# Turning attention probabilities by DMA transposes instead of TensorE transposes, in a two-block graph network

### What is the reference?

```python
h = relu(layernorm(x))
x = x + digcn(h, adj)                 # two layers; graph attention by adj, then layernorm and relu
h = relu(layernorm(x))
q, k, v = heads(h @ Wq.T), heads(h @ Wk.T), heads(h @ Wv.T + bv)      # 12 heads of 32
a = einsum('bnhd,bmhd->bhnm', q, k) * 384 ** -0.5 + adj[:, None]
a = softmax(where(all(a == 0, -1), -inf, a))                          # 128 x 128 a head
x = x + einsum('bhnm,bmhd->bnhd', nan_to_num(a), v) @ Wo.T + bo
```

### What does the change do?

The probabilities are no longer turned by TensorE. The exponential's bias gets 14 ln 2 added (a small VectorE operation for each r), so that `prob` comes out scaled by 2^14. ScalarE copies it to an f16 high half in the same layout, GpSimd subtracts to get the low half, and the SP queue turns each half of each r by a DMA transpose of 128x384 f16, SBUF to SBUF: eight a graph, the high half of an r ahead of its low half, the r in the order 3, 1, 0, 2. `pT` has one buffer, so a transpose waits until the previous graph was weighed. The pipeline becomes one graph deeper: probabilities are made for t-3 and weighed for t-4 (g4). PSUM banks are assigned anew, and the order in every engine's `step` is new.

```diff
@@ semaphores and tiles
+LOG_P_SCALE = 14 * math.log(2.0)
+    def turned(self):
+        return self.at(32, 32)
-        pT_hi = sb("pT_hi", [128, C, R, 128], F16)
-        pT_lo = sb("pT_lo", [128, C, R, 128], F16)
+        shifted_top = sb("shifted_top", [128, R, C])
+        prob_hl = sb("prob_hl", [128, R, 2, C, 128], F16)
+        pT = sb("pT", [128, R, 2, C, 128], F16)
@@ sync
+            def turn_probs(r, g):
+                ready = sp.to_reg(g.done()) if g.in_loop() else g.done()
+                if g.back(1).begun():
+                    read = sp.to_reg(g.back(1).done()) if g.in_loop() else g.back(1).done()
+                    sp.wait_ge(consts_made, 11)
+                    sp.wait_ge(pv_done, read)
+                else:
+                    sp.wait_ge(consts_made, 11)
+                sp.wait_ge(prob_hi_made[r], ready)
+                sp.dma_start_transpose(pT[:, r, 0], prob_hl[:, r, 0].rearrange("p c m -> p (c m)")
+                                       ).then_inc(probs_turned[r], 16)
+                sp.wait_ge(consts_made, 11)
+                sp.wait_ge(prob_lo_made[r], ready)
+                sp.dma_start_transpose(pT[:, r, 1], prob_hl[:, r, 1].rearrange("p c m -> p (c m)")
+                                       ).then_inc(probs_turned[r], 16)
...
                 if g3.exists():
-                    store(g3)
+                    turn_probs(3, g3)
+                    turn_probs(1, g3)
+                    turn_probs(0, g3)
+                    turn_probs(2, g3)
+                if g4.exists():
+                    store(g4)
@@ gpsimd
+            def probs_lo(r, g):
+                pool.wait_ge(prob_hi_made[r], g.done())
+                if g.back(1).begun():
+                    pool.wait_ge(probs_turned[r], g.back(1).turned())
+                pool.tensor_tensor(prob_hl[:, r, 1], prob[:, r], prob_hl[:, r, 0],
+                                  ALU.subtract).then_inc(prob_lo_made[r], 1)
@@ scalar
             def head_exps(r, g):
-                act.wait_ge(score_made[r], g.done())
+                act.wait_ge(top_shifted[r], g.done())
                 if g.back(1).begun():
-                    for b in {0: (0,), 1: (0, 1), 2: (1, 2), 3: (2,)}[r]:
-                        act.wait_ge(pT_done[b], g.back(1).done())
+                    act.wait_ge(prob_lo_made[r], g.back(1).done())
...
-            def probs_hi(b, g):
-                act.wait_ge(pT_done[b], g.done())
-                if g.back(1).begun():
-                    act.wait_ge(pv_done, g.back(1).done())
-                act.activation(pT_hi[:, b], pT_ps[b][:, :].rearrange("p (a n) -> p a n", a=R), ACT.Copy,
-                               scale=P_SCALE).then_inc(pT_hi_made[b], 1)
+            def probs_hi(r, g):
+                act.wait_ge(prob_made[r], g.done())
+                if g.back(1).begun():
+                    act.wait_ge(probs_turned[r], g.back(1).turned())
+                act.activation(prob_hl[:, r, 0], prob[:, r], ACT.Copy).then_inc(prob_hi_made[r], 1)
@@ vector
-            def probs_lo(b, g):
-                dve.wait_ge(pT_hi_made[b], g.done())
-                dve.scalar_tensor_tensor(pT_lo[:, b].rearrange("p a n -> p (a n)"), pT_ps[b][:, :], P_SCALE,
-                                         pT_hi[:, b].rearrange("p a n -> p (a n)"), ALU.mult,
-                                         ALU.subtract).then_inc(pT_lo_made[b], 1)
+            def shift_top(r, g):
+                dve.wait_ge(score_made[r], g.done())
+                dve.tensor_scalar(shifted_top[:, r, :], top_neg[:, r, :], LOG_P_SCALE, None,
+                                  ALU.add).then_inc(top_shifted[r], 1)
@@ tensor
-            def transpose_probs(b, g):
-                for a in range(R):
-                    r, c = divmod(b * R + a, C)
-                    if a == 0 or c == 0:
-                        pe.wait_ge(prob_made[r], g.done())
-                    ins = pe.transpose(pT_ps[b][:, a * 128:(a + 1) * 128], prob[:, r, c, :], ident[:, :])
-                ins.then_inc(pT_done[b], 1)
             def weigh_by_probs(g):
                 pe.wait_ge(v_lo_made, g.done())
-                for b in range(C):
-                    pe.wait_ge(pT_lo_made[b], g.done())
-                    for a in range(R):
-                        r, c = divmod(b * R + a, C)
+                for r in range(R):
+                    pe.wait_ge(probs_turned[r], g.turned())
+                    for c in range(C):
```

More of the change, by code:

```diff
@@ L19 @@
+import math
 from contextlib import ExitStack
@@ L35 @@
 H_SCALE = 2.0 ** 10
-P_SCALE = 2.0 ** 14
+LOG_P_SCALE = 14 * math.log(2.0)
 W_TOP = 2.0 ** 14
@@ L197, in two_gnn_blocks @@
         banks = [ctx.enter_context(nc.psum_tensor(f"bank{i}", [128, 512], F32)) for i in range(8)]
[L198 to L206, removed]
+        u_ps = [banks[7][:, 0:128], banks[0][:, 0:128]]
+        adjT_ps, expT_ps = banks[3][:, 0:128], banks[4][:, 0:128]
+        val_ps = [(banks[0], banks[4], banks[7]), (banks[5], banks[3], banks[6])]
+        ctx_ps = [banks[0], banks[4]]
+        t_ps = {0: banks[0][:, 0:D], 1: banks[0][:, 0:D], 2: banks[2][:, 0:D]}
+        q_ps, k_ps, v_ps = banks[0], banks[3], banks[2]
+        s_ps = [banks[7], banks[5], banks[1], banks[6]]
+        pv_ps = banks[1][:, 0:H * (HD + 1)]
         oT_ps = banks[7][:, 0:D]
@@ L229, in two_gnn_blocks @@
         s_done = [sem(f"s_done{r}") for r in range(R)]
-        pT_done = [sem(f"pT_done{b}") for b in range(C)]
         pv_done, oT_done, wo_done = sem("pv_done"), sem("oT_done"), sem("wo_done")
@@ L257, in two_gnn_blocks @@
         self_copied = [sem(f"self_copied{l}") for l in range(L)]
-        pT_hi_made = [sem(f"pT_hi_made{b}") for b in range(C)]
+        prob_hi_made = [sem(f"prob_hi_made{r}") for r in range(R)]
         oT_hi_made = sem("oT_hi_made")
@@ L266, in two_gnn_blocks @@
         self_made = [sem(f"self_made{l}") for l in range(L)]
-        pT_lo_made = [sem(f"pT_lo_made{b}") for b in range(C)]
+        prob_lo_made = [sem(f"prob_lo_made{r}") for r in range(R)]
+        top_shifted = [sem(f"top_shifted{r}") for r in range(R)]
+        probs_turned = [sem(f"probs_turned{r}") for r in range(R)]
         out_made = sem("out_made")
@@ L338, in step @@
             def step(t):
-                g1, g2, g3 = t.back(1), t.back(2), t.back(3)
+                g1, g2, g3, g4 = t.back(1), t.back(2), t.back(3), t.back(4)
                 if t.exists():
@@ L411, in step @@
             def step(t):
-                g1, g2, g3 = t.back(1), t.back(2), t.back(3)
+                g1, g2, g3, g4 = t.back(1), t.back(2), t.back(3), t.back(4)
+                if g3.exists():
+                    residual_and_bias(g3)
                 if g2.exists():
                     scale_adj(g2)
-                    rstd_of(3, g2, res_step[3])
+                if g4.exists():
+                    v_lo_of(g4)
                 if t.exists():
@@ L421, in step @@
                 if g3.exists():
-                    v_lo_of(g3)
+                    probs_lo(3, g3)
+                if g2.exists():
+                    rstd_of(3, g2, res_step[3])
+                if g3.exists():
+                    probs_lo(2, g3)
                 if g1.exists():
                     rstd_of(2, g1, ctx_var_made[1])
+                if g3.exists():
+                    probs_lo(1, g3)
                 if t.exists():
                     self_bias(0, t)
+                if g3.exists():
+                    probs_lo(0, g3)
+                if t.exists():
                     rstd_of(1, t, ctx_var_made[0])
-                if g1.exists():
-                    residual_and_bias(g1)
             pool.wait_ge(bias_bounds_made, len(spread))
@@ L536, in step @@
             def step(t):
-                g1, g2, g3 = t.back(1), t.back(2), t.back(3)
+                g1, g2, g3, g4 = t.back(1), t.back(2), t.back(3), t.back(4)
+                if g4.exists():
+                    score_sums(3, g4)
+                if g1.exists():
+                    hT_hi_of(1, g1, val_done[1][SELF])
                 if g3.exists():
-                    head_exps(0, g3)
+                    score_sums(1, g3)
                     head_exps(1, g3)
@@ L542, in step @@
                     graph_exp(1, g1)
+                if g3.exists():
+                    probs_hi(1, g3)
+                if g1.exists():
                     self_copy(1, g1)
                 if g3.exists():
-                    probs_hi(2, g3)
+                    head_exps(3, g3)
                 if t.exists():
@@ L548, in step @@
                 if g3.exists():
-                    score_sums(1, g3)
-                    probs_hi(0, g3)
-                    probs_hi(1, g3)
+                    probs_hi(3, g3)
+                    head_exps(2, g3)
                 if t.exists():
                     graph_exp(0, t)
[L554 to L557, removed]
                 if g1.exists():
                     squares_of(1, g1)
+                if g3.exists():
+                    probs_hi(2, g3)
```

(238 more changed lines are left out.)

51 lines of the change are left out of this document (5 added, 46 removed).

### What does the profiler show before the change?

How to read it: one execution, slowest core, us unless ns; L and a number is a source line. 1 busy time by engine, 2 the same in 40 slices (tenths; PEclk the granted TensorE clock), 3 DMA queues, 4 the chain that set the end, 5 groups by cost and what they waited for, 6 DMA issues and landing times.

```text
span 3044.1 us, 96784 instructions
## 1 busy us (share of the span) xinstructions
PE 2941.5 (97%) x32000; PEld 2163.6 (71%) x32000; DVE 2739.9 (90%) x10578; ACT 1903.3 (63%) x7179; POOL 880.3 (29%) x1297
## 2 busy tenths in 40 slices
PE   0899999999999999999999999999999999999997
PEld 0577777777777777777777777777777777777775
DVE  7799999999999999999999999999999999999995
ACT  1366666666666666666666666666666666666664
POOL 0233233233233232232232232232232232232231
PEclk9999999999999999999999999999999999999997
DMA  3000000000000000000000000000000000000000
GB/s 116 14 21 19 23 19 18 23 19 18 23 19 18 23 19 18 23 19 18 23 19 18 23 19 18 23 19 18 23 19 18 23 19 18 23 19 18 23 19 11
DMA packets 61774, 67.39 MB, mean 22 GB/s; under 512 B 7216, under 2 KB 61744, under 8 KB 61744
## 3 DMA queue, kind: packets, MB, share of 16 engines
q1 hardware_dynamic: 61024, 67.00, 7.0%
q10 hardware_dynamic: 720, 0.01, 0.0%
HBM read 41.83 MB, written 25.17 MB: 22 GB/s over the span
## 4 chain that ended last, share of the span: by engine, by line
PE 96%; DVE 2%; issue 1%; ACT 0%; DMA 0%; POOL 0%; POOLq 0%; SPq 0%; DVEq 0%; ACTq 0%
PE bank L1026 24%; PE bank L1027 23%; PE bank L1028 23%; PE bank L1066 11%; PE bank L1102 5%; PE bank L1034 4%; PE bank L1092 3%; PE bank L1120 1%; PE bank L1055 0%; PE bank L1059 0%; DVE bounds L596 0%; DVE wd_raw L946 0%; DVE wd_lo L606 0%; DVE w_sum L944 0%; DMA wd_raw<-in_w_digcn 0%
## 5 line engine op out<-in xcount | busy, mean ns | idle before, releaser
L1026 PE MATMUL bank<-wd_hi,hT_hi 128*128 128x384 f16 x2304 | 754.0, 327 | 0.0
L1027 PE MATMUL bank<-wd_lo,hT_hi 128*128 128x384 f16 x2304 | 753.7, 327 | 0.0
L1028 PE MATMUL bank<-wd_hi,hT_lo 128*128 128x384 f16 x2304 | 753.5, 327 | 0.0
L497 ACT ACTIVATE score_junk<-score_neg 128x128 f32<-128x128 f32 x1536 | 453.2, 300 | 217.0 <-DVE top_neg L795 217.0
L487 ACT ACTIVATE prob<-score_neg,top_neg 128x128 f32<-128x128 f32 x1536 | 465.0, 388 | 0.0
L795 DVE CUSTOM_DVE_ANT_0 score_neg<-bank,adj_s,scl 128x128 f32<-128x128 f32 x1536 | 446.6, 347 | 0.1
L374 POOL TENSOR_TENSOR rstd<-var,half_neg 128x1 f32<-128x1 f32 x512 | 281.3, 549 | 472.7 <-DVE var L752 421.5
L457 ACT ACTIVATE hT_hi<-bank 128x384 f16<-128x384 f32 x384 | 188.7, 491 | 334.5 <-PE bank L1034 334.5
L1026 PE MATMUL bank<-hT_hi,wm_hi 128*128 128x128 f16 x2304 | 397.0, 221 | 0.1
L1027 PE MATMUL bank<-hT_lo,wm_hi 128*128 128x128 f16 x2304 | 396.9, 221 | 0.0
L1028 PE MATMUL bank<-hT_hi,wm_lo 128*128 128x128 f16 x2304 | 396.8, 221 | 0.0
(11 more groups left out here) (156 smaller groups left out, 7767.0 us busy)
## 6 DMA issues: line engine op xcount, KB each, us to landing
x_in<-in_x SPq DMA_DIRECT2D x128, 192.0 KB, 2.3
out<-out_sb SPq DMA_DIRECT2D x128, 192.0 KB, 1.9
adj_in<-in_adj SPq DMA_DIRECT2D x128, 64.0 KB, 1.7
wd_raw<-in_w_digcn SPq DMA_DIRECT2D x6, 576.0 KB, 8.6
wm_raw<-in_w_mha SPq DMA_DIRECT2D x4, 576.0 KB, 11.1
bd<-in_b_digcn SPq DMA_DIRECT2D x6, 192.0 KB, 7.9
lnw<-in_ln_w SPq DMA_DIRECT2D x2, 192.0 KB, 7.5
lnb<-in_ln_b SPq DMA_DIRECT2D x2, 192.0 KB, 7.5
```

The costliest lines, as they stand in the source:

```text
L497: ins = act.activation(score_junk[:, r, c, :], score_neg[:, r, c, :], ACT.Copy, accum_out=score_sum[:, r, c:c + 1])
L1026: pe.matmul(out_ap, a_hi, b_hi, start=first, stop=False)
L1027: pe.matmul(out_ap, a_hi, b_lo, start=False, stop=False)
L1028: return pe.matmul(out_ap, a_lo, b_hi, start=False, stop=last)
```

### How fast was the old version?

| what | value |
|---|---|
| median of 3 runs | 3047.09 us |
| the profiled execution's own time | 3045.84 us |
| its span in the trace | 3044.1 us |
| TensorE matmul (PE) busy | 2941.5 us, 97% |
| VectorE (DVE) busy | 2739.9 us, 90% |
| ScalarE (ACT) busy | 1903.3 us, 63% |
| GpSimd (POOL) busy | 880.3 us, 29% |
| share of the ending chain | PE 96%, DVE 2%, issue 1% |
| DMA | mean 22 GB/s |

### What happened to the run time?

Run time went down by 0.64%.

After the change the kernel takes 3025.77 us (median of 6 runs, 3019.94 to 3033.01) against 3045.55 us before (6 runs, 3043.34 to 3047.14): a ratio of 0.9936, 95% interval 0.9921 to 0.9951. It is faster by 20 us, not by the forecast 140 or so.

The account below looks back on a forecast made before the run. The prediction took TensorE to bound the steady state: 3047 us, less 169 for the removed transposes, plus 10 for the deeper pipeline and 17 for new TensorE idling, gives 2905 us, range 2865 to 3200.

Parts of the forecast that it names:

- TensorE's share: On TensorE, twelve f32 probability transposes go: 1.32 us a graph less, from 22.8 us to a floor of about 21.4.
- the forecast 169: Microseconds saved over 128 graphs by taking 1.32 us of probability transposes a graph from TensorE.
- VectorE's share: On VectorE, three splits of 0.68 us go and four tiny shifts come: from 20.9 to about 19.5 us a graph.
- new TensorE idling: On TensorE, 15 to 20 us in all allowed for VectorE's narrow margin and GpSimd's queued powers; 17 in the sum.
- The pipeline's depth: At the kernel's end, one more graph in the pipeline was estimated to add some 10 us.
- The strongest way to the other side: On the DMA queue, eight transposes at 3 us take 24 us a graph; kernel about 3200 us; chance of slower 0.33.
- The forecast's other fear: On GpSimd, small powers queue behind subtractions that wait for ScalarE; covered by the 15 to 20 us idling allowance.
- The four shifts: On VectorE, four added operations called tiny, counted within its fall to about 19.5 us a graph.
- 2 us under the period: VectorE's margin: about 19.5 us a graph against TensorE's floor of about 21.4 us.

### Why was the prediction right about the direction and wrong about the size?

**The main cause.** The change freed TensorE as intended, but put four subtractions of 128x384 a graph on GpSimd, and while one runs, a VectorE operation that starts behind it and reads two SBUF tiles is held until about its end. Layer 0's diagonal product (`diag_junk`, attention weights times the diagonal of the adjacency) took 1.00 us in place of 0.27, and the 12-column product `inv_kept`, with which the heads' outputs are scaled, 663 ns on average in place of 167. Both come on VectorE shortly ahead of the second block's normalisation, for which TensorE then waited 29.8 us of 1000. With the subtractions cut to one column, and all else as after the change, the kernel took 2907.6 us in place of 3025.8; with all the work kept and one subtraction put behind the operation after it on GpSimd, 2955.2 us; with `inv_kept` moved later on VectorE as well, 2925.2 us. The kernel after the change shows the same without any edit: two graphs in a row took 45.08 to 45.10 us where one of their `inv_kept` happened to start ahead of a subtraction or level with it and took 0.17 us, and 45.71 to 45.74 us where neither did.

**TensorE's share was right.** The forecast took 1.32 us a graph off TensorE, to a floor of 21.4 us. With the subtractions small the period was 21.51 us against 22.78 before, so 127 x 1.27 = 161 us were to be had before the deeper pipeline's cost, close to the forecast 169.

**VectorE's share was the step that failed.** The forecast let VectorE fall from 20.9 to about 19.5 us a graph by adding and taking away durations, and so allowed only 15 to 20 us of new TensorE idling in the whole kernel. Measured, VectorE's busy time stayed at 930.5 x 22.44 / 1000 = 20.9 us a graph, and TensorE idled 33.1 us of each 1000, 0.74 us a graph or some 95 us in all. Three splits of 0.68 us had gone from VectorE, but four shifts of 0.27 us had come, and the two blocked products had grown by 0.73 and 0.50 us. With the small subtractions VectorE's busy time was 922 x 21.51 / 1000 = 19.8 us a graph. The sum took durations read while GpSimd was mostly idle and used them for a kernel that loads it with four more operations. The trace of before held one warning. The diagonal product there, in min/median/max ns:

```profile
L682 DVE CUSTOM_DVE_ANT_0 diag_junk<-e_u,adj_diag x256: 236/279/831, 76.8 to 2986.6; 128x128 f32<-128x128 f32 x128
```

One form, one shape, and a maximum three times the median. It is a single one of the 256, near the end of the kernel, beside an addition on GpSimd:

```profile
2986.58 0.83 DVE L682 CUSTOM_DVE_ANT_0 diag_junk<-e_u,adj_diag 128x128 f32<-128x128 f32 x1
```
```profile
2986.26 1.00 POOL L380 TENSOR_TENSOR self_val<-self_raw,bd 128x384 f32<-128x384 f32 x1 [2.26 <-ACT self_raw L505]
```

It ended 0.15 us after the addition, as the blocked ones after the change end 0.15 us after the subtraction. The page "SBUF — State Buffer" of the Trainium skill (Who interferes with whom) says that a VectorE instruction with two SBUF inputs contends with a GpSimd instruction that reads SBUF, through a shared read port. The timeline after the change agrees: the diagonal product took 1.00 us when it started 0.28 us behind a subtraction, and 0.27 us with none beside it.

**The pipeline's depth cost more than was allowed.** The forecast put one more graph in flight at 10 us. The first output came 24.6 us later (172.9 against 148.3 us), about one whole period. The period fell from 22.78 to 22.44 us, which over 127 periods is worth 43 us; the later first output took more than half of that back.

**The strongest way to the other side did not occur.** It had each DMA transpose hold the queue for 3 us and TensorE wait for it. They landed after 2.3 us, and TensorE's list of waits between 1000 and 2000 us names none of them. With a third of each turned the kernel took 3041.2 us, no less. The range of 2865 to 3200 us was held open upwards for slow transposes; that 3026 us lies inside it is luck, for it came there by another mechanism. The forecast's other fear, that GpSimd's small powers queue behind the subtractions, did not count either: the VectorE operations that read them waited 3.4 us for them in the whole execution.

**The four shifts were neither tiny nor on the path.** The four small operations that add 14 ln 2 average 270 ns, 1.1 us a graph. Without them the kernel took 3036.6 us, no faster: VectorE then waited 26.0 us of 1000 for ScalarE's `hT_hi` instead. So being 2 us under the period says little; what counts is which stretch of an engine's order lies between two waits that bind.

### What carries over to other kernels?

Before moving elementwise work to GpSimd, list the VectorE operations that read two SBUF tiles and will run beside it. They can last until the GpSimd operation ends, whatever their own size: a product of 12 columns went from 0.17 to 0.87 us. Look at the spread of one shape's durations as well as the mean, and place the GpSimd work beside VectorE operations that take one of their two tiles from PSUM: a pair of such operations (`val`) took 1.01 us beside a subtraction and 1.00 to 1.01 us without one. Here the place of two instructions was worth 100 us, five times the change itself.

### What was not expected of the hardware?

A tiny operation is hit as hard as a large one. Over the whole kernel after the change, VectorE's 12-column product, in min/median/max ns:

```profile
L873 DVE TENSOR_TENSOR inv_kept<-inv_sum,kept x128: 170/869/956, 160.5 to 3016.7; 128x12 f32<-128x12 f32 x128
```

It took 0.17 us in 49 of the 128 graphs and 0.67 to 0.96 us in the others. A product that started 0.02 us or more ahead of a subtraction was always short, one that started 0.04 to 0.28 us behind its start always long; within 0.01 us both occurred. That may be why this kernel's runs spread over 13 us where those of before spread over 4. GpSimd is held too: a subtraction took 1.13 us, at 1499.92 us, where VectorE's `sides`, with two SBUF inputs, had started 0.06 us ahead of it, and 0.92 us at 1497.25. With one column the two took 0.41 and 0.20 us. The DMA transposes of 128x384 f16 from SBUF to SBUF landed after 2.3 us, as a plain load of 192 KB did; with 128x128 in each, in the run that turned a third, it was 2.3 us too. The page "VectorE: DVE Perf Modes" of the Trainium skill (The three transpose paths) gives 1309 ns for 128x128 bf16 by DMA. The 2.3 us here are f16, count from issue to landing and come from a queue with eight transposes a graph, so no run here timed that figure by itself.
